# Squares of a channel mix on VectorE instead of ScalarE, with a new order of work and new PSUM homes

**Profiler page.** The page is one execution under the profiler, slowest core; times in us unless marked ns, Lnnn a source line. Parts: engine busy times, 40 slices in busy tenths (PEclk is TensorE's granted clock), DMA queues, the critical chain, the costliest instruction groups (busy, mean ns, idle before and its releaser), DMA issues.

```text
span 219.4 us, 2835 instructions; the slowest of 8 cores (217.0 to 219.4 us)
## 1 busy us (share of the span) xinstructions
PE 168.3 (77%) x802; PEld 109.9 (50%) x802; DVE 175.9 (80%) x385; ACT 131.9 (60%) x379; POOL 33.8 (15%) x48
## 2 busy tenths in 40 slices
PE   0279969598632589896578769999987999779664
PEld 0223633215410353574356457989764888546453
DVE  0497999999959989889999999743688669868950
ACT  2047300084741134499869899999999987542552
POOL 3102000002990000112201400121311011010000
PEclk9999958789995556999999999999999999988999
DMA  4899300000000000000000000000000000000001
GB/s 90 143 259 231 115 0 0 3 0 0 1 0 0 0 0 4 0 0 0 0 1 0 3 1 0 0 4 0 0 0 1 3 1 3 1 0 0 24 24 48
DMA packets 7103, 5.28 MB, mean 24 GB/s; under 512 B 1200, under 2 KB 6320, under 8 KB 7088
## 3 DMA queue, kind: packets, MB, share of 16 engines
q1 hardware_dynamic: 7088, 5.11, 9.4%
HBM read 4.58 MB, written 0.52 MB: 23 GB/s over the span
## 4 chain that ended last, share of the span: by engine, by line
issue 34%; PE 27%; DVE 13%; ACT 9%; POOL 8%; DMA 4%; SPq 3%; POOLq 0%; DVEq 0%; ACTq 0%
PE ps L1229 6%; DMA xa<-in_x 4%; PE ps L1246 3%; POOL w_mixed L444 3%; DVE hid L1576 2%; DVE state L1793 2%; PE ps L1171 2%; PE ps L1312 2%; PE ps L1321 2%; PE ps L1163 2%; PE ps L1105 1%; POOL w_mixed L442 1%; DVE hid L1569 1%; PE ps L1197 1%; PE ps L1267 1%
## 5 line engine op out<-in xcount | busy, mean ns | idle before, releaser
L1229 PE MATMUL ps<-wguT,hqcol 128*128 128x352 f32 x64 | 24.6, 521 | 1.4 <-ACT hqcol L669 1.4
L1793 DVE TENSOR_TENSOR_SCAN state<-beta,outer 128x512 f32<-128x512 f32 x16 | 18.4, 1202 | 0.0
L1229 PEld LDWEIGHTS ps<-wguT,hqcol 128*128 128x128 f32 x64 | 12.7, 212 | 9.9 <-issue 5.8
L1576 DVE SCALAR_TENSOR_TENSOR hid<-hidcol,hid 128x704 f32<-128x704 f32 (+2 forms) x20 | 17.1, 856 | 0.6 <-ACT hidcol L682 0.2
L598 ACT ACTIVATE beta<-ps,bbeta 128x510 f32<-128x510 f32 x4 | 2.7, 682 | 19.2 <-PE ps L1138 19.2
L1246 PE MATMUL ps<-hidcol,wdT 128*128 128x256 f32 (+1 forms) x48 | 11.6, 381 | 1.1 <-ACT hidcol L691 1.1
L410 POOL TENSOR_TENSOR rstd_of_z<-squares_z,minus_half 128x2 f32<-128x2 f32 x4 | 2.8, 703 | 60.3 <-ACT zn L543 60.3
L1105 PE MATMUL ps<-const,hq 128*128 128x128 f32 x16 | 4.5, 346 | 9.3 <-DVE hq L1739 9.2
L562 ACT ACTIVATE hqcol<-ps,mod_cols 128x256 f32<-128x256 f32 x8 | 4.5, 563 | 11.7 <-PE ps L1105 10.2
L404 POOL TENSOR_TENSOR rstd_of_f<-squares_f,minus_half 128x2 f32<-128x2 f32 x8 | 6.6, 830 | 30.4 <-ACT hq L534 30.4
L676 ACT ACTIVATE th<-ps 128x352 f32<-128x352 f32 x16 | 7.1, 465 | 6.8 <-PE ps L1229 6.6
(11 more groups left out here) (233 smaller groups left out, 492.2 us busy)
## 6 DMA issues: line engine op xcount, KB each, us to landing
xa<-in_x SPq DMA_DIRECT2D x2, 256.0 KB, 7.3
const<-in_const SPq DMA_DIRECT2D x1, 512.0 KB, 6.2
out<-xb SPq DMA_DIRECT2D x4, 128.0 KB, 1.8
state<-in_wmod SPq DMA_DIRECT2D x1, 384.0 KB, 10.3
outer<-in_wqk SPq DMA_DIRECT2D x1, 256.0 KB, 4.9
state<-in_wmod SPq DMA_DIRECT2D x1, 256.0 KB, 7.1
ex<-in_w_gate_up SPq DMA_DIRECT2D x2, 128.0 KB, 6.3
hid<-in_w_gate_up SPq DMA_DIRECT2D x2, 128.0 KB, 3.8
```

What stands on the lines that cost most here:

```text
L1229: t_.matmul(bank(f"f{l}_{'gu'[g]}{t}", u)[:, 0:I_FF], hqcol[l][:, toks(u)][:, t * P:(t + 1) * P], wguT[:, l, g, :], start=True, stop=True) ...
L1576: return v.scalar_tensor_tensor(dst, mag, low, dst, ALU.max, (ALU.add, ALU.subtract)[part])
L1793: return v.tensor_tensor_scan(state[:, m, c, :], beta[:, m, :], src, 0.0, ALU.mult, ALU.add)
```

**Timings so far.**

| | before |
|---|---|
| time, median of 3 runs | 221.57 us (221.46 to 227.0) |
| profiled execution, span of its slowest core (core 4) | 219.4 us |
| spans of its 8 cores | 217.0 to 219.4 us |
| VectorE (DVE) busy | 175.9 us (80%) |
| TensorE (PE) matmuls busy | 168.3 us (77%) |
| ScalarE (ACT) busy | 131.9 us (60%) |
| GpSimd (POOL) busy | 33.8 us (15%) |

**Computes.**

```python
xn2 = layer_norm(x, ln2_w, ln2_b)
lx2 = time_shift(xn2)
fk = (xn2 * f_time_mix_k + lx2 * (1.0 - f_time_mix_k)) @ f_w_key      # 128 -> 512
fr = (xn2 * f_time_mix_r + lx2 * (1.0 - f_time_mix_r)) @ f_w_recept
vk = jnp.square(jax.nn.relu(fk)) @ f_w_value                          # 512 -> 128
x = x + jax.nn.sigmoid(fr) * vk
```

```python
def fp4_quant_dequant(x):
    xb = x.reshape(shape[:-1] + (shape[-1] // BLOCK, BLOCK))
    scale = jnp.maximum(jnp.max(jnp.abs(xb), axis=-1, keepdims=True) / 6.0, 1e-12)
    q = _GRID[jnp.searchsorted(_MID, jnp.abs(xb / scale))] * jnp.sign(xb / scale) * scale
...
h = silu(fp4_linear(x, w_gate)) * fp4_linear(x, w_up)
return fp4_linear(h, w_down)
```

**Modification.** The squares become a multiplication of the tile with itself on VectorE. The lists of TensorE, VectorE, ScalarE and GpSimd are put in a new order, BANK is new in nearly every entry, and some waits are added for the new homes. No other arithmetic is changed. The diff, cut to its core:

```diff
@@ BANK (PSUM homes), all entries laid out anew
-        ... "c_f0": (2, 2, 2, 4), "c_f1": (4, 4, 6, 6),
-        ... "c_vk": (4, 2, 2, 2), "c_x": (14, 10, 10, 6), ...
+        ... "c_f0": (2, 0, 6, 12), "c_f1": (14, 12, 4, 14), ...
+        ... "c_vk": (14, 12, 14, 10), "c_x": (0, 10, 2, 2), ...
@@ ScalarE
-            def c6s(u, h):
-                after(act, s_fkr, u, 2, h + 1)
-                two = fkr[:, 2 * h:2 * h + 2, toks(u)]
-                s.activation(two, two, ACT.Square).then_inc(s_fk2, 1)
...
+            b6g(0, 2)
+            weight_magnitudes(1, 0)
+            b6c(0, 2)
             c4l(1)
+            c6(0, 0)
+            c6(0, 1)
             table(EXP)
             c3(1)
-            b6g(0, 2)
-            c6(0, 0)
-            b4(0, 3)
-            c6(0, 1)
-            c6s(0, 0)
-            c6s(0, 1)
...
+            c6(1, 0)
+            c6(1, 1)
+            c2(2)
+            weight_magnitudes(1, 1)
+            c1v(3)
...
@@ VectorE
+            def c6s(u, h):
+                after(dve, s_fkr, u, 2, h + 1)
+                two = fkr[:, 2 * h:2 * h + 2, toks(u)]
+                v.tensor_tensor(two, two, two, ALU.mult).then_inc(s_fk2, 1)
...
             b1q(0, 2, 0)
-            round_weights(1, 0, 0)
+            weight_scales(1, 0, 0)
+            weight_scales(1, 0, 1)
+            weight_scales(1, 0, 2)
...
             c4a(0, 0)
             c4a(0, 1)
-            center_output1()
             b1q(0, 3, 0)
-            round_weights(1, 0, 2)
-            round_weights(1, 1, 0)
...
             c7(0)
             c1n(2)
+            round_weights(1, 0, 0)
+            round_weights(1, 0, 1)
+            round_weights(1, 0, 2)
+            weight_scales(1, 1, 0)
+            weight_scales(1, 1, 1)
             c5k(1)
-            round_weights(1, 1, 1)
-            round_weights(1, 1, 2)
             mean_a1(3)
+            weight_scales(1, 1, 2)
+            weight_scales(1, 1, 3)
+            c6s(1, 0)
+            c6s(1, 1)
...
+            round_weights(1, 1, 0)
+            round_weights(1, 1, 1)
...
+            round_weights(1, 1, 2)
@@ TensorE
             c5(0)
-            turn_weights(1, 0)
...
-            turn_weights(1, 1)
...
             c2(2)
-            c8(0)
+            turn_weights(1, 0)
...
+            turn_weights(1, 1)
...
+            turn_weights(1, 2)
```

More of the change, by code:

```diff
@@ L458, in _ @@
             mixed_weights(3)
+            halve_values()
+            power_z0(0)
+            power_z0(1)
             power_f0(0)
@@ L850, in _ @@
             a6s(0)
+            a6s(1)
             a6n(0)
-            a6s(1)
+            a6n(1)
             a7(0)
-            weight_magnitudes(0, 0)
+            a7(1)
+            a3m(1)
+            a3t(1)
             a8(0)
-            a6n(1)
-            a7(1)
             b1v(0, 0)
             a8(1)
-            a3m(1)
             b1v(0, 1)
-            a3t(1)
             b1c(0, 0)
+            a1b(1)
+            b1(0, 0)
             b1c(0, 1)
-            b1(0, 0)
             weights_out(0, 0)
@@ L870, in _ @@
             b3(0, 0, 0)
-            a1b(1)
+            b3(0, 0, 1)
             b1(0, 1)
-            b3(0, 0, 1)
             a5y(1)
+            weight_magnitudes(0, 1)
             a6s(2)
             b2(0, 1)
+            b4(0, 0)
+            a6n(2)
             a6s(3)
-            weight_magnitudes(0, 1)
-            a6n(2)
+            b3(0, 1, 0)
+            a7(2)
+            weights_out(0, 2)
             a6n(3)
-            b4(0, 0)
-            a7(2)
+            b3(0, 1, 1)
+            a8(2)
             a7(3)
[L884 to L887, removed]
+            b5(0, 0)
             b1v(0, 2)
-            b5(0, 0)
-            table(EXP)
-            decay()
             a8(3)
+            b4(0, 1)
             b6g(0, 0)
@@ L897, in _ @@
             c1v(0)
-            b4(0, 1)
-            weight_magnitudes(1, 0)
+            table(EXP)
+            decay()
+            b5(0, 1)
             c1(0)
+            b1(0, 2)
             b1c(0, 3)
             c2s(0)
-            b1(0, 2)
             c2n(0)
+            b6g(0, 1)
             c2(0)
-            b5(0, 1)
-            weight_magnitudes(1, 1)
+            b6c(0, 1)
+            c1v(1)
+            b1(0, 3)
             b2(0, 2)
-            b1(0, 3)
-            b6g(0, 1)
             c4(0, 0)
@@ L914, in _ @@
             c4(0, 3)
-            b6c(0, 1)
             c4e(0, 0)
             c4e(0, 1)
-            c1v(1)
+            c1(1)
+            b2(0, 3)
             table(SILU)
             b3(0, 2, 0)
+            c2s(1)
             b3(0, 2, 1)
[L922 to L925, removed]
             b3(0, 3, 0)
             c2n(1)
-            b4(0, 2)
+            c3(0)
+            b3(0, 3, 1)
             c2(1)
-            b3(0, 3, 1)
             table(EXP_LOG)
             c4l(0)
+            b4(0, 2)
             c4(1, 0)
             c4(1, 1)
-            c4(1, 2)
             c4e(1, 0)
             c5s(0)
+            c4(1, 2)
             c4(1, 3)
@@ L943, in _ @@
             c5x(0)
+            b4(0, 3)
+            b6g(0, 2)
+            weight_magnitudes(1, 0)
+            b6c(0, 2)
             c4l(1)
+            c6(0, 0)
+            c6(0, 1)
             table(EXP)
             c3(1)
-            b6g(0, 2)
-            c6(0, 0)
-            b4(0, 3)
-            c6(0, 1)
-            c6s(0, 0)
-            c6s(0, 1)
-            c5s(1)
-            b6c(0, 2)
-            c6h(0)
-            weights_out(1, 0)
[L957 to L974, removed]
-            c8(0)
+            c6h(0)
+            c1v(2)
+            b5(0, 3)
+            c5s(1)
+            c1(2)
+            c9(0)
+            c5m(1)
+            b6g(0, 3)
+            c5n(1)
+            c5x(1)
+            c2s(2)
+            b6c(0, 3)
+            c8(0)
+            c2n(2)
+            c6(1, 0)
[3 more added lines that the diff above has]
+            c1v(3)
+            weights_out(1, 0)
+            b1v(1, 0)
             c6h(1)
@@ L998, in _ @@
             c4(3, 2)
+            c4e(3, 0)
             c5s(2)
-            c4e(3, 0)
             c4(3, 3)
+            c4e(3, 1)
+            b1(1, 0)
             c5m(2)
-            b1c(1, 1)
-            c4e(3, 1)
+            b1v(1, 1)
             c5n(2)
-            b2(1, 0)
+            c4l(3)
             c5x(2)
-            weights_out(1, 2)
-            c4l(3)
             table(SILU)
             c3(3)
+            b1c(1, 1)
+            weights_out(1, 1)
             c6(2, 0)
+            b2(1, 0)
+            c6(2, 1)
+            c6h(2)
+            c5s(3)
+            weights_out(1, 2)
+            c5m(3)
             b1(1, 1)
-            c6(2, 1)
-            c6s(2, 0)
-            c6s(2, 1)
             b3(1, 0, 0)
+            c5n(3)
+            c5x(3)
+            c9(2)
             b3(1, 0, 1)
-            c5s(3)
-            c6h(2)
-            c5m(3)
+            c8(2)
             b2(1, 1)
-            c5n(3)
-            c9(2)
-            c5x(3)
+            b1v(1, 2)
+            c6(3, 0)
+            c6(3, 1)
             b4(1, 0)
             b3(1, 1, 0)
[L1028 to L1033, removed]
+            b1c(1, 2)
+            b1(1, 2)
+            c6h(3)
             b3(1, 1, 1)
-            b1c(1, 2)
-            c6h(3)
             c9(3)
+            c8(3)
+            b2(1, 2)
             b4(1, 1)
-            c8(3)
-            b1(1, 2)
             b1v(1, 3)
+            b3(1, 2, 0)
+            b3(1, 2, 1)
+            b1c(1, 3)
             b5(1, 0)
-            b1c(1, 3)
-            b2(1, 2)
-            b3(1, 2, 0)
+            b6g(1, 0)
             b1(1, 3)
-            b3(1, 2, 1)
+            b4(1, 2)
             b2(1, 3)
             b3(1, 3, 0)
-            b4(1, 2)
             b3(1, 3, 1)
             b5(1, 1)
-            b6g(1, 0)
-            b6c(1, 0)
             b4(1, 3)
             b6g(1, 1)
-            b6c(1, 1)
             b5(1, 2)
@@ L1060, in _ @@
             b6g(1, 2)
+            b6c(1, 0)
+            b6c(1, 1)
             b6g(1, 3)
@@ L1348, in _ @@
             a3b(0, 1)
+            pe.wait_ge(s_bm_th, 1)
             a2(0, 0)
+            pe.wait_ge(s_bm_th, 2)
             a2(0, 1)
             a3(0, 0)
+            a3(0, 1)
             a1(1)
             a3m(0)
-            a3(0, 1)
-            pe.wait_ge(s_phi, 1)
             modulations(0)
-            pe.wait_ge(s_bm_th, 3)
+            pe.wait_ge(s_phi, 2)
             modulations(1)
+            pe.wait_ge(s_mod, 3)
             a4d(0)
[L1360 to L1363, removed]
             a5(0, 0)
             a5(0, 1)
+            a3(1, 0)
+            pe.wait_ge(s_mod, 4)
+            a3(1, 1)
+            pe.wait_ge(s_qsh, 2)
             a3b(1, 0)
             a3b(1, 1)
+            a2(1, 0)
+            a3m(1)
+            pe.wait_ge(s_bm_th, 4)
+            a2(1, 1)
+            pe.wait_ge(s_bm_th, 5)
             a4(0, 0, 0)
@@ L1387, in _ @@
             b1R(0, 0)
```

(284 more changed lines are left out.)

222 lines of the change are left out of this document (81 added, 141 removed), and 11 rows, old and new, of the table BANK.

**Effect.** Faster: a run takes 3.2% less time than it did.

The kernel after the change takes 214.4 us (214.42 and 214.43), against 221.6 us before. The ratio is 0.968, with a 95% interval of 0.965 to 0.972: 3.2% faster, about 7.0 us. Where a run has a time beside its ratio, it is the ratio times 221.57 us.

The account below looks back on a forecast made before the run. ScalarE was taken as the fullest engine from about 139 to 184 us; it loses 5.1 us and gains 1.25 us, so up to 3.85 us, about 3 kept: 221.6 - 3 = 218.5 us, range 214.5 to 222.8 us.

Parts of the forecast that it names:

- the stretch of the squares: About 139 to 184 us, where ScalarE was taken as the fullest engine, busy 19.32 of the 20 us after 140.
- up to 3.85 us of which 3 are kept: ScalarE from about 139 to 184 us: 5.1 us of squares leave, 1.25 us of weights' magnitudes enter; about 3 us kept.
- the sum: The forecast's reckoning for the whole kernel: 221.6 - 3 = 218.5 us, the 3 us being ScalarE's kept gain.
- the eight products: The squares as 128x512 multiplications on VectorE, 0.686 us each, 5.5 us in all.
- 13.7 us of idle time: VectorE's idle time from 140 to 180 us, 9.5 + 4.2 us, claimed to hold the 5.5 us of moved squares.
- up to 3 us more are won ahead of 140 us: Ahead of 140 us VectorE, full there, has less to do; this gain stood only for the range's lower end.
- the four passes counted: Rounding of layer 1's weights, two passes each of about 0.95 and 0.53 us, 3.0 us, moved behind 140 us.
- the magnitudes: The weights' magnitudes, 1,120 columns, claimed to add about 1.25 us to ScalarE's full stretch.
- the strongest way to end slower: TensorE's last channel-mix products wait for squares on VectorE, about 1 us in each of 4 units: 222.6 us.

**Why the prediction was wrong.**

The change moved the kernel from 221.6 to 214.4 us, a ratio of 0.968 (0.965 to 0.972). The forecast was 218.5 us, with a range of 214.5 to 222.8 us. The direction held; the gain was 7 us and not 3.

**The main cause of the measured outcome** is two moves of work that pay in the new order of all engines and did not pay in the old one. First, the rounding and part of the scaling of layer 1's feed-forward weights, about 4.9 us of VectorE, went from ahead of the first output of layer 1's recurrence to behind it. With them put back early, the new kernel took 219.3 us (4.8 us more), and that output came at 125.6 and not at 121.6 us; before the change it came at 129.2 us. Second, the squares left ScalarE: with them alone put back, the new kernel took 217.6 us (3.1 us more), all of it behind that output (94.1 against 91.0 us). With both put back the new order took 223.1 us, 1.5 us more than the kernel before: it had that output at 127.4 and not at 129.2 us, but took 93.9 and not 90.2 us behind it, so that its gain and its cost nearly cancel. The old order with only the weights moved took 226.1 us. With only the squares moved it took 225.5 us, and 223.0 us with unit 0's squares a few places earlier. So the squares are worth 3 to 4 us and the weights about 5 us in the new order; in the old one the weights' move cost 4.5 us and the squares' move up to 4 us, by where they stand.

**That ScalarE bounds the stretch of the squares, and gains up to 3.85 us of which 3 are kept.** As the price of the squares' move in the new kernel this held: 3.1 us, and 3.8 us with the weights early; 5.1 us left ScalarE. As a difference to the kernel before it did not, since the part behind the first recurrence output is no shorter than it was (91.0 against 90.2 us): the rest of the new order, which the sum priced at nothing, costs 3.7 us there (93.9 against 90.2 us with both moves put back), and the squares win 3 of them back. That the sum's 3 us and the measured 3.1 us agree is in part luck. In the old order the same move gave nothing, and cost 4 us where TensorE's 16 products waited 2.38 us for squares that stood a few places too late in VectorE's list. What bounds a stretch is not only the fullest engine.

**That the eight products fit into VectorE's 13.7 us of idle time at 0.686 us each.** Right in both numbers: they took 0.686 us, and in the new kernel TensorE waited for them 0.4 us in all. The Trainium skill, in "VectorE: DVE Perf Modes", section "The TRN2 errata", gives (N+151)/0.96 ns for an addition of two fp32 tensors; taken for a multiplication too, that is an estimate of 691 ns for 512 columns. By that formula the trace agrees, with 686 ns. Fitting is necessary and not sufficient, as the two old-order runs show: 225.5 us with unit 0's squares behind the last rounding, 223.0 us with them two or three places earlier. The Trainium skill, in "PSUM — Partial Sum Buffer", section "Engine vs sequencer instructions", says that the queues of VectorE and ScalarE are strictly first in, first out, and that matmuls start and complete in program order; the trace of the old order with the squares alone moved agrees with it: TensorE stood for 2.38 us, and no product that comes later in its list began before the 16 that waited. With the squares earlier that wait was gone.

**That up to 3 us more are won ahead of 140 us: the step that failed.** The sum left out what is won there, and at most 3 us stood for the lower end of the range. The first recurrence output came 7.6 us earlier. The late weights are the larger part of it: their move measured as the larger of the two gains, 4.8 us (5.5 us with the squares on ScalarE). The rest of the new order brings the output forward too, by 1.8 us on the slowest cores and 4.2 us by the medians of the cores, and was not in the sum either. Two errors lie in the weights' part. The moved work was sized too small: of the four passes counted, three went behind the first recurrence output (about 2.5 us; the fourth had been behind it already), and with them the last pass over 768 columns (0.96 us) and the scaling of the down weights (about 1.5 us), 4.9 us together. And what it is worth to take work out ahead of that output was not in the sum at all, though VectorE was busy for 28.0 of the last 29.2 us ahead of it (ScalarE, for 24.8). That share could not settle it either: moved in the old order, the same work freed 4.0 us of VectorE from 100 us on and brought the output forward by only 0.6 us.

**That the magnitudes add 1.25 us to ScalarE's full stretch.** Not seen as a loss: with the magnitudes and weights late the part behind the first recurrence output took 91.0 us, with them early 91.2 us, and ScalarE was busy 66.5 and 65.4 us in it.

**That the strongest way to end slower is TensorE waiting for squares behind other work on VectorE.** The mechanism is real and was seen with the squares moved alone in the old order. The new order avoids it: unit 0's squares run at 132.4 us, and TensorE has ahead of the products that read them the transposes of the very unit whose rounding VectorE does ahead of the squares, so both lists have the two in one order; the products waited 0.36 us.

What stays open is which pieces of the new order bring the output forward and make the part behind it longer, and so let both moves pay. One candidate is only read from the lists: on VectorE the new one puts the recurrence's quotient of unit 0 ahead of the gating and scaling of layer 0's unit 2, the old one behind them. No run isolates it. The places of the early weights in the new order were also my choice, so the 223.1 us are for one such order, not for the best.

**What to carry to other kernels.**

When one change moves work and lays out the order anew, price each move in both orders before crediting either: here the squares' move gained 3 us in one order and gained nothing or cost 4 us in the other. A full engine's share doesn't say that unloading it helps; look at what the first output behind it waits for once the load is gone, and at whether the moved work and its reader stand in the same place among their neighbours in both lists. Compare all cores at such an output, and what comes ahead of it and behind it apart: an order can win in one part what it loses in the other, and the total hides both. In the sum, count work that leaves a stretch ahead of a stage's first output at its full size as one case, and at zero as the other, rather than as room only.

**What the runs showed of the hardware that was not expected.**

A reload of ScalarE's function tables costs its own 1.28 us here and no more: in the kernel after, the instruction ahead of it ends at 113.98 us, the load begins at 114.00 us and the next instruction at 115.30 us.

```profile
113.62 0.36 ACT L665 ACTIVATE hqcol<-ps 128x256 f32<-128x256 f32 x1
114.00 1.28 ACT L909 ACT_TABLE_LOAD   x1
115.30 0.46 ACT L672 ACTIVATE th<-ps 128x352 f32<-128x352 f32 x1
```

The Trainium skill, in "ScalarE: Activation LUTs", section "What ACT_TABLE_LOAD costs", has about 1283 ns for the load, which the trace shows, and a further 1380 ns of draining, which it doesn't; here the measurement decides.

A multiplication of a 128x512 tile with itself and ScalarE's square of it cost nearly the same, 0.686 and 0.634 us: for such work the choice of engine is one of place, not of speed.
